# Router logits in a fused attention and mixture-of-experts block: three 8-column products in place of a paired 16-column one

## The edit

The router's weights lie in two tiles, hi and lo, in place of one tile that holds them side by side. Before, one 16-column matmul gave hi*hi and hi*lo next to each other, a second added lo*hi to the first 8 columns, and VectorE summed the two halves and the bias in two operations. Now three 8-column matmuls add up in the same 8 columns of PSUM, and VectorE adds the bias in one operation.

```diff
--- before.py
+++ after.py
@@ -55,7 +55,8 @@
         w2_sb = sb("w2_sb", [P, E * HC, D])
         b2_sb = sb("b2_sb", [P, D])
         wr_sb = sb("wr_sb", [P, E])
-        wr_pair = sb("wr_pair", [P, 2, E], F32R)
+        wr_hi = sb("wr_hi", [P, E], F32R)
+        wr_lo = sb("wr_lo", [P, E], F32R)
         br_sb = sb("br_sb", [P, E])
 
         x_all = sb("x_all", [P, NT, D])
@@ -97,7 +98,6 @@
         x1T_hi = sb("x1T_hi", [P, 2, S], F32R)
         x1T_lo = sb("x1T_lo", [P, 2, S], F32R)
         logits = sb("logits", [P, TT, E])
-        logits_part = sb("logits_part", [P, TT, E])
         top8 = sb("top8", [P, TT, 8])
         top8_at = sb("top8_at", [P, TT, 8], U32)
         gap = sb("gap", [P, TT])
@@ -145,8 +145,8 @@
             sem("ln2_step"), sem("ln2_var_made"), sem("ln2_neg_made"), sem("ln2_rstd_made"), sem("ln2_off_made"),
             sem("x1n_made"))
         x1T_done, x1T_hi_made, x1T_lo_made = sem("x1T_done"), sem("x1T_hi_made"), sem("x1T_lo_made")
-        logits_done, logits_step, logits_made, router_step, gap_made, gap_exp_made, gates_made = (
-            sem("logits_done"), sem("logits_step"), sem("logits_made"), sem("router_step"), sem("gap_made"), sem("gap_exp_made"),
+        logits_done, logits_made, router_step, gap_made, gap_exp_made, gates_made = (
+            sem("logits_done"), sem("logits_made"), sem("router_step"), sem("gap_made"), sem("gap_exp_made"),
             sem("gates_made"))
         gates_zeroed, gatesT_made, b2_done, b2_added = (
             sem("gates_zeroed"), sem("gatesT_made"), sem("b2_done"), sem("b2_added"))
@@ -282,11 +282,10 @@
                     pe.wait_ge(wr_lo_made, 1)
                 pe.wait_ge(x1T_lo_made, b + 1)
                 for t in range(TT):
-                    tok, at = slice(t * P, (t + 1) * P), S + 2 * t * E
-                    nc.tensor.matmul(misc_ps[:, at:at + 2 * E], x1T_hi[:, b % 2, tok], wr_pair[:].rearrange("p k e -> p (k e)"),
-                                     start=True, stop=False, skip_group_check=True)
-                    mm = nc.tensor.matmul(misc_ps[:, at:at + E], x1T_lo[:, b % 2, tok], wr_pair[:, 0, :],
-                                          start=False, stop=True, skip_group_check=True)
+                    tok = slice(t * P, (t + 1) * P)
+                    for k, (xt, w) in enumerate(((x1T_hi, wr_lo), (x1T_lo, wr_hi), (x1T_hi, wr_hi))):
+                        mm = nc.tensor.matmul(misc_ps[:, S + t * E:S + (t + 1) * E], xt[:, b % 2, tok], w[:],
+                                              start=(k == 0), stop=(k == 2), skip_group_check=True)
                 mm.then_inc(logits_done, 1)
 
             def project_v(b):
@@ -692,11 +691,8 @@
 
             def take_logits(b):
                 dve.wait_ge(logits_done, b + 1)
-                parts = misc_ps[:, S:S + 2 * TT * E].rearrange("p (t k e) -> p t k e", k=2, e=E)
-                nc.vector.tensor_tensor(logits_part[:], parts[:, :, 1, :], br_sb[:].unsqueeze(1).to_broadcast([P, TT, E]),
-                                        ALU.add).then_inc(logits_step, 1)
-                dve.wait_ge(logits_step, b + 1)
-                nc.vector.tensor_tensor(logits[:], parts[:, :, 0, :], logits_part[:], ALU.add).then_inc(logits_made, 1)
+                nc.vector.tensor_tensor(logits[:], misc_ps[:, S:S + TT * E].rearrange("p (t e) -> p t e", e=E),
+                                        br_sb[:].unsqueeze(1).to_broadcast([P, TT, E]), ALU.add).then_inc(logits_made, 1)
 
             def choose_experts(b):
                 at = ROUTER_STEPS * b
@@ -829,9 +825,9 @@
             q_lo(1)
             ln1(5 * TT, NT, 4)
             dve.wait_ge(small_in, 112)
-            nc.vector.tensor_copy(wr_pair[:, 0, :], wr_sb[:]).then_inc(wr_hi_made, 1)
+            nc.vector.tensor_copy(wr_hi[:], wr_sb[:]).then_inc(wr_hi_made, 1)
             dve.wait_ge(wr_hi_made, 1)
-            nc.vector.tensor_tensor(wr_pair[:, 1, :], wr_sb[:], wr_pair[:, 0, :].bitcast(F32), ALU.subtract).then_inc(wr_lo_made, 1)
+            nc.vector.tensor_tensor(wr_lo[:], wr_sb[:], wr_hi[:].bitcast(F32), ALU.subtract).then_inc(wr_lo_made, 1)
             dve.wait_ge(pool_made, 1)
             dve.wait_ge(gates_zeroed, 1)
             for i in range(2, PERIODS):
```

## What the kernel has to compute

```python
x = x + xattn(layernorm(x), ctx, ctx, W_Q, W_K, W_V, W_O)   # 8 heads of 16, softmax over the heads
x = x + ffn(layernorm(x), Wr, br, W1, b1, W2, b2)

def ffn(x, Wr, br, W1, b1, W2, b2):           # E = 8 experts, top K = 2, hidden 256
    logits = einsum('btd,de->bte', x, Wr) + br
    topv, topi = top_k(logits, 2)
    gates = softmax(where(selected by topi, logits, -inf))
    h = relu(einsum('btd,edh->bteh', x, W1) + b1)
    return einsum('bte,bteh,ehd->btd', gates, h, W2) + einsum('bte,ed->btd', gates, b2)
```

## The kernel as it stood

| | |
|---|---|
| median of 3 runs | 220.43 us (220.3 to 221.13) |
| time of the profiled execution | 221.13 us |
| its span in the profile | 219.3 us |
| TensorE matmuls busy | 191.8 us (87%), 1632 matmuls |
| TensorE weight loads busy | 167.5 us (76%) |
| VectorE busy | 168.4 us (77%) |
| ScalarE busy | 132.7 us (61%) |
| GpSimd busy | 122.7 us (56%) |
| mean granted TensorE clock | 0.976 of full speed |

### Profiler output for the unedited kernel

One profiled execution on the slowest core, in us unless ns is written; L12 is line 12 of the kernel. 1 busy time (PEld: TensorE's weight loads), 2 busy tenths in 40 slices (PEclk: granted clock), 3 DMA queues, 4 the chain that ended last, 5 costly groups with the idle time before them and its releaser, 6 DMA issues.

```text
span 219.3 us, 4749 instructions
## 1 busy us (share of the span) xinstructions
PE 191.8 (87%) x1632; PEld 167.5 (76%) x1632; DVE 168.4 (77%) x453; ACT 132.7 (61%) x317; POOL 122.7 (56%) x143
## 2 busy tenths in 40 slices
PE   0545857749989999999999999999999999999994
PEld 0224535419968997999799979997999799789993
DVE  4477488877886889798978897889799987646532
ACT  2122566665777697668766876677666676545541
POOL 4435499999598629651966196619673974010000
PEclk9999988995999999999999999999999999999999
DMA  6768997554402323242314131413000000000000
GB/s 178 210 189 218 222 337 230 146 164 127 125 19 99 96 75 96 74 124 71 99 64 130 65 106 58 135 60 112 3 0 24 3 1 3 24 3 1 24 3 24
DMA packets 22055, 20.52 MB, mean 94 GB/s; under 512 B 1904, under 2 KB 20368, under 8 KB 22032
## 3 DMA queue, kind: packets, MB, share of 16 engines
q1 hardware_dynamic: 19280, 18.75, 30.1%
q10 hardware_dynamic: 2752, 1.48, 2.7%
HBM read 12.88 MB, written 7.34 MB: 92 GB/s over the span
## 4 chain that ended last, share of the span: by engine, by line
PE 78%; POOL 10%; DMA 5%; issue 2%; DVE 2%; ACT 1%; SPq 1%; DVEq 0%
PE y_ps L379 27%; PE h_ps L367 21%; PE score_ps L307 7%; PE score_ps L317 6%; PE misc_ps L328 6%; POOL quarter_sum L862 4%; POOL half_sum L860 3%; PE misc_ps L349 2%; DMA q_stack<-q_scratch 2%; PE misc_ps L277 2%; DMA x_all<-in_x 2%; PE score_ps L367 2%; PE misc_ps L336 1%; PE misc_ps L296 1%; POOL e_sum L865 1%
## 5 line engine op out<-in xcount | busy, mean ns | idle before, releaser
L532 ACT ACTIVATE hT<-h_ps,b_sb 128x256 f32<-128x256 f32 x118 | 49.4, 470 | 36.5 <-PE h_ps L367 36.4
L379 PE MATMUL y_ps<-w_sb,hT 128*128 128x128 f32 x512 | 68.5, 277 | 0.0
L379 PEld LDWEIGHTS y_ps<-w_sb,hT 128*128 128x128 f32 x512 | 63.6, 191 | 3.6 <-issue 2.0
L860 POOL TENSOR_TENSOR half_sum<-e_sb 128x512 f32<-128x512 f32 x32 | 41.9, 1310 | 36.1 <-ACT e_sb L510 35.4
L688 DVE TENSOR_TENSOR attn<-e_sb,e_rcp 128x1024 f32<-128x1024 f32 x32 | 46.0, 1438 | 5.0 <-ACT e_rcp L517 5.0
L680 DVE TENSOR_REDUCE shift_m<-score_ps 128x128 fp32r<-128x1024 f32 x32 | 38.6, 1209 | 4.0 <-PE score_ps L307 4.0
L862 POOL TENSOR_TENSOR quarter_sum<-half_sum 128x256 f32<-128x256 f32 x32 | 38.2, 1193 | 2.5
L367 PE MATMUL h_ps<-x1T_hi,w_lo 128*128 128x256 f32 x118 | 38.4, 325 | 1.2 <-issue 1.1
L510 ACT ACTIVATE e_sb<-score_ps 128x1024 f32<-128x1024 f32 x32 | 32.8, 1024 | 8.8 <-PE score_ps L317 8.7
L751 DVE SCALAR_TENSOR_TENSOR acc<-y_ps,gates,acc 128x128 f32<-128x128 f32 x96 | 29.1, 343 | 8.6 <-PE y_ps L379 6.9
L367 PE MATMUL h_ps<-x1T_lo,w_hi 128*128 128x256 f32 x118 | 33.6, 285 | 0.0
(11 more groups left out here) (88 smaller groups left out, 240.6 us busy)
## 6 DMA issues: line engine op xcount, KB each, us to landing
k_scratch<-k_parts SPq DMA_DIRECT2D x16, 256.0 KB, 2.6
k_stack<-k_scratch SPq DMA_DIRECT2D x16, 256.0 KB, 3.7
q_stack<-q_scratch SPq DMA_DIRECT2D x32, 128.0 KB, 2.8
q_scratch<-q_parts SPq DMA_DIRECT2D x8, 256.0 KB, 2.1
w_sb<-in_w SPq DMA_DIRECT2D x1, 1024.0 KB, 9.1
out_y<-y_out SPq DMA_DIRECT2D x8, 128.0 KB, 1.9
x_all<-in_x ACTq DMA_DIRECT2D x1, 768.0 KB, 6.3
ctxT<-in_ctx_t SPq DMA_DIRECT2D x1, 640.0 KB, 6.5
```

The source lines that it names most:

```text
L379: mm = nc.tensor.matmul(y_ps[:, j % 2, t * D:(t + 1) * D], hT[:, j % 2, c, t * P:(t + 1) * P], w2_sb[:, e * HC + c, :], start=(c == 0), st ...
L532: op = nc.scalar.activation(hT[:, j % 2, c, :], hidden(j)[:, c * S:(c + 1) * S], ACT.Relu, bias=b1_sb[:, e * HC + c:e * HC + c + 1])
L860: nc.gpsimd.tensor_tensor(half_sum[:], e[:, 0:HQ // 2], e[:, HQ // 2:HQ], ALU.add).then_inc(sum_step, 1)
```

## Expected

The prediction took TensorE to bound the kernel: two more matmuls an entry, 0.22 us, over eight entries add 1.8 us, with VectorE's saving off the path. 220.43 us plus 1.8 gives 222.2 us, 80% range 221.4 to 222.8 us.

## Timing with the edit

The kernel now needs 1.1% more time.

The changed kernel took 223.03 us at the median (222.69 to 223.42, 4 runs), the kernel before 220.49 us (220.3 to 221.13, 4 runs). The ratio is 1.0111, with a 95% interval of 1.0082 to 1.0141: slower by 2.4 us (1.8 to 3.1); the two medians lie 2.5 us apart. The profiled execution of the changed kernel took 222.06 us, with a span of 220.3 us.

A forecast was written before the change was run, and what follows sets the result against it.

The forecast's parts named there:

- TensorE bounds the kernel there: From 89 to 199 us TensorE is busy for practically all of every 22 us stretch, VectorE for 15 to 20 us.
- A matmul of 8 columns costs one 0.11 us step, 0.22 us an entry: At each entry's router, six matmuls in place of four add 0.22 us; halving one product's columns returns 0.01 us at most.
- The VectorE operation saved, about 0.2 us an entry, is off the path: Behind each router, one VectorE operation fewer saves about 0.2 us, but TensorE doesn't stop for the logits, so nothing is gained.
- the rival by which VectorE set the pace: At the accumulator hand-over, VectorE's saved 0.2 us an entry comes through, TensorE's steps hide in gaps: 219.2 us; no own chance.
- Entry 0 costs at most its 0.22 us, partly hidden in idle time: In the start, where TensorE still has some idle time, part of the first entry's 0.22 us may be hidden.
- The base of 220.43 us and the range: Whole kernel: 220.43 us before the change, plus 1.8 us, gives 222.2 us, with an 80% range of 221.4 to 222.8 us.

## Afterwards

### Why the prediction was wrong in its size

The forecast was 1.8 us more, 222.2 us with a ceiling of 222.8; measured were 223.03 us, 2.5 us above the median of the kernel before. The main cause of the slowdown is what was forecast. TensorE sets the pace, and each added router matmul, with the weight load that comes with it, is one more fixed step of 0.11 us in its order. In the profiles the kernel before needs 125.63 us from the end of entry 1's router to the end of entry 7's, and the changed kernel 126.86 us: 0.20 us an entry, at a full granted clock in both. With TensorE's six matmuls alone and VectorE's two operations left as they were, that stretch took 126.90 us and the kernel 1.8 us more than before. With two further matmuls an entry it took 128.15 us and the kernel 3.9 us more.

Point by point:

- **TensorE bounds the kernel there.** Right. It was busy for 22.00 of 22.00 us in each of the stretches from 89 to 177 us, before and after.
- **A matmul of 8 columns costs one 0.11 us step, 0.22 us an entry.** Right. The router's piece went from 0.34 to 0.57 us and the period of an entry grew by 0.20 us; with eight matmuls the piece was 0.79 us. The Trainium skill ("TensorE: Matmul & The Clock Gate", section "LDWEIGHTS (loading the stationary operand)") has the load's time grow with the columns of the stationary operand, not with the contraction; for the 128 columns here it gives 128 / 1.2 = 107 ns, an estimate. At full clock the spacing of the loads in this trace is near it, 0.11 to 0.12 us from one start to the next, though each load is in flight for 0.19 us, and no run here varies its columns or its contraction. At half clock the trace shows 0.21 us a step, and there the measurement decides. Every matmul here has a load of its own, so the runs price the two together and don't say which of them sets the step.
- **The VectorE operation saved, about 0.2 us an entry, is off the path.** Right for the steady stretch, and the rival by which VectorE set the pace is out. (Its price was also added up wrong: eight times 0.2 us off 220.43 us are 218.8 us, not 219.2 us.) With that part of the change alone it took 125.66 us, as before. The whole kernel then took 220.39 us, a ratio of 0.9977 (0.9954 to 1.0001), so a small gain outside that stretch is neither shown nor excluded.
- **Entry 0 costs at most its 0.22 us, partly hidden in idle time.** Wrong, and this is the term of the sum that failed. It was priced at full clock, but the router of entry 0 stands in a stretch of several microseconds at half the granted clock (0.50), and its piece of the chain grew by 0.42 us (0.65 to 1.07 us). Nor was there idle time to hide in: from 50 to 56 us TensorE was busy for all of every 2 us. With the new form in entry 0 alone the kernel took 221.51 us, 1.0 us (0.6 to 1.5) more than before. In place of less than 0.22 us that term was 0.4 us by the chain and 1.0 us by the timed runs.
- **The base of 220.43 us and the range.** The base held: the kernel before took 220.49 us beside the changed one, and 220.30 and 220.83 us in later sets of 17 and 29 runs on two chips. The range was too narrow, and that is the other step that failed. It was drawn around a median of three runs that lay within 0.8 us, while the 29 runs went from 219.74 to 222.69 us. The ceiling left 0.6 us above the middle, and 223.03 us fell over it by 0.2 us. The changed kernel timed again, in 9 runs, took 222.67 us, under that ceiling, so on which side of it the first four runs fell was also a matter of luck.

The sum with the measured terms: seven entries after entry 0 at 0.20 us are 1.4 us, and entry 0's two steps 0.4 us where they stand, together 1.8 us. The 9 runs of the changed kernel showed 1.9 us (1.1 to 2.7). The 2.4 us of the first comparison has 1.8 us at the lower end of its interval. So the measured terms bring 1.8 us of it, and the remaining 0.6 us stays open.

What stays open is the start. The kernel with only entry 0 changed calls for about 0.6 us beyond its two steps, while the one with only entry 0 left as before (1.6 us, 1.0 to 2.2, beside 1.9 us of the full change) puts entry 0's share at 0.3 us, with an uncertainty as large as the difference between the readings. In the eight profiles the end of entry 1's router stood anywhere from 74.78 to 76.35 us, in an order that doesn't follow the number of matmuls.

From entry 0's router on, the profiles do say what made that order: where the half-clock stretch lay. It began before entry 0's router in all eight, was equally long in all to within 0.1 us, and ended between 53.8 and 55.9 us. Take the time from the end of entry 0's router to the end of entry 1's and subtract half of the half-clock time in it, which TensorE spends without a gap; its idle time behind the return is 1.1 us in all eight. That leaves 22.56 to 22.64 us in the three kernels with four matmuls in entry 1's router, 22.73 to 22.86 us in the four profiles with six, and 23.0 us with eight. If the return doesn't move with the router, as the equal lengths suggest, 0.42 us put in ahead of it is worth only about 0.2 us behind it, an estimate, since what is pushed past the return runs at full clock. The sum would then be 1.6 us and not 1.8, and entry 0's 1.0 us in the timed runs the less explained. What the timed runs had ahead of entry 0's router stays unknown, as they have no trace.

### What to carry to other kernels

Where TensorE is full and matmuls are as narrow as here (8 and 16 columns, each with its own 128-column weight load), count matmuls, not columns: putting two products that share a stationary operand side by side in one wider matmul saved one step of 0.11 us each time, and an operation removed from an engine that isn't the bottleneck paid nothing for it. Price the start by itself and at the clock granted there, and compare a stretch that repeats (here six entries, equal to within 0.05 us between kernels of the same matmul count) before comparing spans whose starts scatter by more than a microsecond. Give a range at least the scatter of single runs, and don't take that scatter from three of them.

### What the hardware showed that was not expected

The granted clock falls to half between 47 and 49 us in each of the eight profiles, just before entry 0's router runs, and at less regular places also earlier, between 30 and 43 us. Before its fall TensorE had waited much: from 44 to 48 us of the kernel before it was busy for 1.67 of 4 us. The stretch in question, for the kernel before (the value behind the five engines is the granted clock as a share of 2.4 GHz, so 0.50 is 1.2 GHz):

```profile
44.00:46.00 2.00, 0.85 (x4) 0.34 (x4) 1.93 (x8) 1.33 (x5) 2.00 (x4) 1.00 0.02 8
46.00:48.00 2.00, 0.82 (x3) 0.31 (x3) 1.81 (x2) 1.32 (x4) 1.92 (x3) 1.00 0.90 242
48.00:50.00 2.00, 0.92 (x4) 0.73 (x5) 0.42 (x1) 1.30 (x2) 1.84 (x3) 0.62 0.93 282
50.00:52.00 2.00, 2.00 (x12) 2.00 (x11) 1.28 (x2) 0.62 (x2) 2.00 (x4) 0.50 0.01 3
52.00:54.00 2.00, 2.00 (x11) 1.91 (x10) 1.86 (x11) 1.15 (x4) 1.84 (x3) 0.50 0.89 237
54.00:56.00 2.00, 2.00 (x11) 1.83 (x10) 1.73 (x6) 1.26 (x5) 1.19 (x1) 0.68 0.12 25
```

And for the changed kernel:

```profile
46.00:48.00 2.00, 0.91 (x4) 0.39 (x4) 1.78 (x2) 1.29 (x4) 1.92 (x3) 0.81 0.99 259
48.00:50.00 2.00, 1.51 (x6) 1.14 (x7) 0.42 (x1) 1.30 (x2) 1.84 (x3) 0.50 0.78 249
50.00:52.00 2.00, 2.00 (x11) 2.00 (x10) 1.61 (x5) 0.62 (x2) 2.00 (x4) 0.50 0.11 20
52.00:54.00 2.00, 2.00 (x11) 1.91 (x10) 1.97 (x7) 1.12 (x4) 1.84 (x3) 0.50 0.88 236
54.00:56.00 2.00, 2.00 (x16) 1.89 (x15) 1.84 (x6) 1.83 (x7) 1.17 (x1) 0.98 0.04 6
```

In the changed kernel's profile the half-clock stretch began and ended about a microsecond earlier, so more of entry 0's expert matmuls ran at full clock. By the rows from 54 to 56 us (0.68 and 0.98) the clock came back at about 55.3 us in the kernel before and 54.1 us in the changed one. Half of those 1.2 us, 0.6 us, is what TensorE gained by it, an estimate. Entry 0's router also began 0.4 us earlier (50.68 and 50.28 us), behind scores that the change doesn't touch. That is why the span was only 1.0 us longer although the steady part alone cost 1.2 us: between two single profiles, the place of this stretch and the scatter ahead of it hid what the change did in the start.
